# Score passes alternated with transposes, output projection in two halves, expert products moved to other slots

## The edit

Each of the first six score passes of a slot is followed by one transpose of probabilities (two more follow at the end); the first four passes of the second half are each followed by one chunk of an x or z transpose. The output projection's tiles 0 and 1 stand ahead of the first half, tiles 2 and 3 behind it, and the weighted values behind those. An expert product now stands right after the queries, in slots 5, 6, 7 and the next batch's slot 0. The x transposes move to slots 0 to 3, all turned tiles have one PSUM bank, and the statistics of two x tiles stand ahead of q_lo in slots 0 and 1. The second batch is unrolled, and the last three slots have functions of their own (`drain`).

```diff
+            def ff_tile(b, u):
+            if has(b)[2] and u > HALF and not (ends(b) and u - HALF - 1 in LATE_FF):
+                return b, u - HALF - 1
+            if u == 0 and has(b)[0] and not (isinstance(b, int) and b < 2):
+                return b - 1, TT - 1
...
+            def score_pass(u, half, i):
+                tt, n = i // 3, i % 3
+                toks = slice((2 * half + tt) * P, (2 * half + tt + 1) * P)
+                mm = pe.matmul(ps[:, SCORE, tt * W2:(tt + 1) * W2], (q_lo if n == 2 else q_hi)[:, toks],
+                               k_bd[:, 1 if n == 1 else 0, u, :], start=(n == 0), stop=(n == 2))
+                if i == 5:
+                    mm.then_inc(s_s_mm, 1)
+            def turn_prob(b, u, i):
+                e, t = i // TT, i % TT
+                mm = pe.transpose(ps[0:JN, prob_bank(b, u, e), t * P:(t + 1) * P],
+                                  prob[:, u % 2, 2 * t + e, :], ident[:])
+                if t == TT - 1:
+                    mm.then_inc(s_pt_mm, 1)
...
             def slot(b, u):                          # TensorE
...
                 three(ps[:, WORK, :], [(wq_hi[:, c, cols], wq_lo[:, c, cols], xt_hi[:, par, c, :], xt_lo[:, par, c, :])
                                        for c in range(DC)], True, True).then_inc(s_q_mm, 1)
...
+                if ff:
+                    feed_forward(*ff, VALUE)
+                if yv:
+                    project(b, u, [0, 1])
...
+                when(pe, s_masked, 2 * g)
+                when(pe, s_q_lo, g + 1)
                 if pv:
                     when(pe, s_prob, g - 1)
...
+                for i in range(2 * TT):
+                    if i < 6:
+                        score_pass(u, 0, i)
+                    if pv:
+                        if i == TT and ff:
+                            when(pe, s_res, TT * (ff[0] - 1) + ff[1] + 1)
+                        turn_prob(b, u, i)
                 if yv:
+                    project(b, u, [2, 3])
...
+                if pv:
+                    weigh_values(b, u)
...
+                when(pe, s_masked, 2 * g + 1)
+                for i in range(6):
+                    score_pass(u, 1, i)
+                    if xt is not None and i < DC:
+                        turn_x_chunk(xt, TURN, i)
+                    if zt is not None and i < DC:
+                        turn_z_chunk(zt, TURN, i)
...
             def slot(b, u):                          # VectorE
...
                 if prev and u == 3:
                     y_stats(b, [2, 3])
                     y_aggregate(b, [0, 1, 2, 3])
                     y_variance(b, [0, 1, 2, 3])
+                if zt is not None:
+                    y_gain(b, zt, row[:, zt, :])
+                for t in X_STATS.get(x_slot(b, u), []) if nxt else []:
                     x_stats(b + 1, t)
+                when(dve, s_q_hi, g + 1)
+                dve.tensor_tensor(q_lo[:], ps[:, WORK, :], q_hi[:].bitcast(F32), ALU.subtract).then_inc(s_q_lo, 1)
+                if xt is not None:
+                    x_norm(b + 1, xt)
+                if zt is not None:
+                    x1(b, zt, b)
+                    x1_stats(b, zt)
+                if ff:
+                    result(*ff, VALUE)
+                if zt is not None:
+                    z_shift(b, zt)
+                if sv and (ff or not pv):
+                    total(b, u)
...
+                unmask(b, u, 0)
...
+                if sv and pv and not ff:
+                    total(b, u)
...
+                if pv:
+                    attended_lo(b, u)
+                unmask(b, u, 1)
+                if xt is not None:
+                    x_lo(b + 1, xt, TURN)
+                if zt is not None:
+                    z_lo(b, zt, TURN)
+                when(dve, s_masked, 2 * g + 2)
+                dve.tensor_reduce(s_top[:], prob[:, u % 2, :, :], AX.X, ALU.max).then_inc(s_top_ok, 1)
```

More of the change, by code:

```diff
@@ L286, in last_unit, with prob_bank, value_bank @@
             return isinstance(b, int) and NU * b + u - lag == NU * B - 1
-        def turned_bank(b, u):
-            return SCORE if last_unit(b, u, 2) else WORK + 1
+        TURN, VALUE = WORK + 1, WORK + 2
+        def prob_bank(b, u, e):
+            if last_unit(b, u, 2):
+                return (SCORE, TURN)[e]
+            if isinstance(b, int) and b == B:
+                return (WORK, VALUE)[e]
+            return (TURN, VALUE)[e]
+        def value_bank(b, u):
+            return WORK if last_unit(b, u, 2) else VALUE
         def output_of(b, u, lag):
@@ L313, in splits_in, with run @@
             return []
[L315 to L320, removed]
+        def run(engine, slot, drain):
+            for b in range(2):
+                for u in range(NU):
+                    slot(b, u)
+            with engine.Fori(2, B - 1) as b:
                 for u in range(NU):
@@ L337, in unit_back, with x_tile, z_tile @@
             return there, (u - lag) % NU
-        X_STATS_A, X_STATS_B = {0: [0], 1: [2]}, {0: [1], 1: [3]}
-        X_NORM_A, X_NORM_B = {1: [0], 2: [2, 3]}, {1: [1]}
-        X_TURN_5, X_TURN_7 = {1: [0], 3: [3]}, {1: [1], 2: [2]}
+        X_STATS = {0: [0, 1], 1: [2, 3]}
+        def x_tile(b, u):
+            t = x_slot(b, u)
+            return t if has(b)[1] and 0 <= t < TT else None
+        def z_tile(b, u):
+            return u - HALF if has(b)[2] and u >= HALF else None
+        def ff_tile(b, u):
[3 more added lines that the diff above has]
+                return b - 1, TT - 1
+            return None
         ring = [("v", 0), ("x", 0), ("x", 1), ("v", 1), ("x", 2), ("x", 3), ("v", 2), ("v", 3)]
@@ L463, in batch @@
                         when(sp, s_out, 16 * (TT * (b - 1) + tiles))
+                        if ends(b):
+                            sp.wait_ge(s_x1, TT * b)
                     sp.dma_start(x_res[:], x_tok[bass.ds(b * N, N), :].rearrange("(t p) d -> p t d", p=P))\
@@ L485, in three, with turn_x_chunk @@
                 return mm
+            def turn_x_chunk(t, bank, c):
+                mm = pe.transpose(ps[:, bank, c * P:(c + 1) * P], xin[:, t, c * P:(c + 1) * P], ident[:])
+                if c == DC - 1:
+                    mm.then_inc(s_xt_mm, 1)
             def turn_x(b, t, bank):
@@ L490, in turn_x @@
                 for c in range(DC):
-                    mm = pe.transpose(ps[:, bank, c * P:(c + 1) * P], xin[:, t, c * P:(c + 1) * P], ident[:])
-                mm.then_inc(s_xt_mm, 1)
+                    turn_x_chunk(t, bank, c)
             def keys(j, chunks_of_k):
@@ L534, in _, with turn_z_chunk @@
             pe.wait_ge(s_w_lo, W_O)
[L536 to L541, removed]
+            def score_pass(u, half, i):
[11 more added lines that the diff above has]
+                    mm.then_inc(s_pt_mm, 1)
+            def turn_z_chunk(t, bank, c):
+                mm = pe.transpose(ps[:, bank, c * P:(c + 1) * P], zn[:, t % 2, c * P:(c + 1) * P], ident[:])
+                if c == DC - 1:
+                    mm.then_inc(s_zt_mm, 1)
             def turn_z(b, t, bank):
@@ L545, in turn_z @@
                 for c in range(DC):
-                    mm = pe.transpose(ps[:, bank, c * P:(c + 1) * P], zn[:, t % 2, c * P:(c + 1) * P], ident[:])
-                mm.then_inc(s_zt_mm, 1)
+                    turn_z_chunk(t, bank, c)
             def feed_forward(b, t, bank):
@@ L567, in weigh_values, with project @@
                     cols = slice(vu * P + e * DH, vu * P + (e + 1) * DH)
-                    mm = pe.matmul(ps[DH * e:DH * (e + 1), WORK + 1, :], v_sb[:, cols], p_t[:, e, :],
+                    mm = pe.matmul(ps[DH * e:DH * (e + 1), value_bank(b, u), :], v_sb[:, cols], p_t[:, e, :],
                                    start=True, stop=True)
                 mm.then_inc(s_pv_mm, 1)
+            def project(b, u, tiles):
+                g = b * NU + u
+                yu = (u - 3) % NU
+                o = output_of(b, u, 3)
+                for t in tiles:
+                    if yu == 0 and not (isinstance(b, int) and b == 0):
+                        when(pe, s_y, TT * (b - 1) + t + 1)
+                    toks = slice(t * P, (t + 1) * P)
+                    three(ps[:, t, :], [(o[0][:, toks], o[1][:, toks], wo_hi[:, yu, :], wo_lo[:, yu, :])],
+                          yu == 0, yu == NU - 1).then_inc(s_y_mm, 1)
@@ L572, in slot, with out_ready @@
+            def out_ready(b, u):
+                g = b * NU + u
+                when(pe, s_o_lo, g - 2)
+                if (u - 3) % 2 == 0 and not (isinstance(b, int) and b > 1):
+                    pe.wait_ge(s_w_lo, W_O + (u - 3) % NU // 2 + 1)
             def slot(b, u):
-                cur, nxt, prev = has(b)
                 g = b * NU + u
[L575 to L587, removed]
+                pv, _ = unit_back(b, u, 2)
+                yv, _ = unit_back(b, u, 3)
+                xt, zt, ff = x_tile(b, u), z_tile(b, u), ff_tile(b, u)
+                if u == 0:
+                    when(pe, s_xt_lo, TT * (b + 1))
```

(283 more changed lines are left out.)

14 lines of the change are left out of this document (4 added, 10 removed).

## The computation

```python
def block(x, ctx):                                     # per batch: x 512x512, ctx 77x384
    q = (layer_norm(layer_norm(x)) * g_norm) @ Wq      # 512x1024
    k, v = split(ctx @ Wkv)                            # null key and value appended: 78 columns
    attn = softmax(q_h @ k_h.T * 64**-0.5 + mask)      # per head h, 512x78
    y = concat_h(attn @ v_h) @ Wout                    # 512x512
    x1 = x + tanh(g_xattn) * layer_norm(y) * g_out
    z = layer_norm(x1)
    return x1 + tanh(g_ffn) * (z @ W[expert] + b[expert])   # expert = argmax(logits + gumbel)
```

## Baseline

| what | value |
|---|---|
| median of 3 runs | 752.82 us (750.21 to 754.03) |
| profiled execution | 750.78 us, span 749.0 us |
| TensorE busy | 735.3 us, 98% of the span |
| VectorE busy | 542.9 us, 72% |
| ScalarE, GpSimd busy | 303.5 us (41%), 269.2 us (36%) |
| TensorE clock granted | full in all 40 slices |
| chain that ended last | TensorE 89%, VectorE 6%, DMA 2% |
| TensorE's waits named in the trace | 10.1 us in all, none longer than 2.2 us |
| x statistics of one tile, at 372.92 us | 0.68 + 0.18 + 0.15 us in three VectorE operations |

### One profiled run, no edit

How to read it: one execution, slowest core, us unless ns; L and a number is a source line. 1 busy time by engine, 2 the same in 40 slices (tenths; PEclk the granted TensorE clock), 3 DMA queues, 4 the chain that set the end, 5 groups by cost and what they waited for, 6 DMA issues and landing times.

```text
span 749.0 us, 11690 instructions
## 1 busy us (share of the span) xinstructions
PE 735.3 (98%) x3958; PEld 580.7 (78%) x3958; DVE 542.9 (72%) x1022; ACT 303.5 (41%) x523; POOL 269.2 (36%) x247
## 2 busy tenths in 40 slices
PE   7999999999999999999999999999999999999996
PEld 7987777877877778777777787777777787778765
DVE  5957867986579766886579765887479855588465
ACT  7534453542344442543235442544335433444331
POOL 2113434343233432344233442344233532243313
PEclk9999999999999999999999999999999999999999
DMA  7954330201112002200122002110021002000201
GB/s 223 334 187 123 97 125 0 68 16 38 68 32 64 22 14 84 67 14 22 42 73 64 8 28 84 45 37 22 28 70 25 0 36 85 9 0 16 71 9 76
DMA packets 29247, 45.50 MB, mean 61 GB/s; under 512 B 10641, under 2 KB 10657, under 8 KB 29225
## 3 DMA queue, kind: packets, MB, share of 16 engines
q1 hardware_dynamic: 28933, 44.87, 18.1%
q0 software_dynamic: 288, 0.35, 0.2%
q10 hardware_dynamic: 4, 0.00, 0.0%
HBM read 31.77 MB, written 13.43 MB: 60 GB/s over the span
## 4 chain that ended last, share of the span: by engine, by line
PE 89%; DVE 6%; DMA 2%; ACT 1%; POOL 1%; issue 1%; SPq 0%; DVEq 0%; ACTq 0%
PE ps L482 24%; PE ps L484 23%; PE ps L483 23%; PE ps L568 9%; PE ps L602 7%; PE ps L491 2%; PE ps L546 2%; DMA stage<-in_L_xattn_Wkv 1%; DMA stage<-in_L_xattn_Wq 1%; POOL prob L1203 1%; DVE row L974 1%; DVE wv_lo L837 0%; DVE row L967 0%; DVE y_stat L1111 0%; DVE x_stat L851 0%
## 5 line engine op out<-in xcount | busy, mean ns | idle before, releaser
L1203 POOL TENSOR_TENSOR prob<-prob,s_top 128x624 f32<-128x624 f32 x63 | 93.3, 1481 | 295.1 <-DVE s_top L1101 295.1
L1212 POOL TENSOR_TENSOR prob<-prob,s_rcp 128x624 f32<-128x624 f32 x63 | 82.8, 1314 | 126.6 <-DVE s_rcp L1049 126.6
L778 ACT ACTIVATE q_hi<-ps 128x512 fp32r<-128x512 f32 x64 | 38.1, 596 | 164.2 <-PE ps L484 164.2
L482 PE MATMUL ps<-wo_hi,o_hi 128*128 128x512 f32 x252 | 104.3, 414 | 0.0
L482 PE MATMUL ps<-xt_hi,wq_hi 128*128 (+1 forms) x256 | 103.0, 403 | 0.1
L484 PE MATMUL ps<-xt_lo,wq_hi 128*128 (+1 forms) x256 | 100.4, 392 | 0.0
L483 PE MATMUL ps<-xt_hi,wq_lo 128*128 (+1 forms) x256 | 99.9, 390 | 0.0
L484 PE MATMUL ps<-wo_lo,o_hi 128*128 128x512 f32 x252 | 99.5, 395 | 0.0
L483 PE MATMUL ps<-wo_hi,o_lo 128*128 128x512 f32 x252 | 99.5, 395 | 0.0
L1012 DVE TENSOR_TENSOR prob<-ps,mask_bias 128x312 f32<-128x312 f32 x128 | 61.1, 477 | 38.0 <-PE ps L484 37.6
L1088 DVE TENSOR_TENSOR o_lo<-ps,o_hi 128x512 fp32r<-128x512 f32 x63 | 43.5, 690 | 42.4 <-ACT o_hi L808 42.4
(11 more groups left out here) (130 smaller groups left out, 1505.2 us busy)
## 6 DMA issues: line engine op xcount, KB each, us to landing
xin<-in_x SPq DMA_DIRECT2D x32, 256.0 KB, 3.0
x_res<-in_x SPq DMA_DIRECT2D x8, 1024.0 KB, 5.4
out<-row SPq DMA_DIRECT2D x30, 256.0 KB, 2.0
stage<-in_L_xattn_Wkv SPq DMA_DIRECT2D x6, 512.0 KB, 6.4
k_dram<-k_st SPq DMA_DIRECT2D x8, 308.0 KB, 4.9
k_raw<-k_dram SPq DMA_DIRECT2D x16, 154.0 KB, 2.7
v_sb<-v_dram SPq DMA_DIRECT2D x16, 154.0 KB
stage<-in_L_xattn_Wq SPq DMA_DIRECT2D x4, 512.0 KB, 5.4
```

The costliest lines, as they stand in the source:

```text
L482: pe.matmul(out_ap, a_hi, b_hi, start=(first and n == 0), stop=False)
L778: act.activation(q_hi[:], ps[:, WORK, :], ACT.Copy).then_inc(s_q_hi, 1)
L1203: pool.tensor_tensor(prob[:, i, :, :], prob[:, i, :, :], spread(s_top[:]), ALU.subtract)\
L1212: pool.tensor_tensor(prob[:, i, :, :], prob[:, i, :, :], spread(s_rcp[:]), ALU.mult)\
```

## Expected

The prediction took TensorE to bound the kernel where the change acts (98% busy, 89% of the chain of waits). It summed 752.8 − 15 (pairs) + 6 (plain stalls) + 15 (statistics ahead of q_lo) = 759 us, range 741 to 770.

## On the chip

Run time went up by 1.5%.

The changed kernel takes 763.01 us (median of 4 runs, 761.6 to 763.31) against 751.98 us of the kernel before beside it (4 runs): a ratio of 1.0147, 95% interval 1.0129 to 1.0165. Its profiled execution took 763.24 us, with a span of 761.1 us, 12.1 more than before.

The account below looks back on a forecast made before the run.

Parts of the forecast that it names:

- A score pass with a probability transpose costs 0.18 us in place of 0.22: First half of slots on TensorE: alternating saves 0.04 us a pair, six pairs in 63 units, 15 us in all.
- the x and z transposes gain nothing: Second half of slots: x and z transposes load 128 columns, so their pairs with score passes should save nothing.
- The reason: TensorE pairs: a score's 128-column load hides behind a transpose bound by streaming, the transpose's 78-column load behind a score.
- About 0.3 us of stall in slots without an expert product: Ahead of first scores: q_lo takes 1.51 us, six projection passes 1.39; with wake-up and unhidden load, some 20 slots, 6 us.
- The statistics ahead of q_lo in some 14 slots: VectorE: x or y statistics stand ahead of q_lo, behind an x_lo; estimated 1.1 us a slot, 15 us added.
- The sum of the stalls: Waits ahead of first scores: 6 us in slots without an expert product plus 15 us from statistics ahead of q_lo.
- The other side: If VectorE has q_lo ready in most slots, the pairs' gain stays, near 740 us; faster by over 0.5% given 0.28.

## Afterwards

### Why the prediction was right

The forecast was 759 us, slower than before; 763.0 was measured. The main cause: the first scores stand half an output projection earlier than before, and q_lo is not ready there. With the first scores made independent of q_lo (that part of the scores left out) the changed kernel took 737.3 us in place of 763.0, so this wait costs 25.7 us. Without the wait the alternation is worth 14.1 us: 751.4 us not alternated, 737.3 alternated. With neither the wait nor the alternation the kernel takes 751.4 us, the time of the kernel before (751.1 beside it), so nothing else of the change is left over. That TensorE bounds the kernel in these slots, that the alternation gains and that the wait costs more than it gains was forecast and held; the forecast took the wait too small, 21 us in place of 25.7.

- **A score pass with a probability transpose costs 0.18 us in place of 0.22, and the x and z transposes gain nothing (15 us in all).** The pair was right: 0.185 us in the trace. The terms were sized wrong in opposite directions. Without the wait for q_lo, a slot that has neither x nor z transposes takes 8.76 us alternated and 8.93 not (slot 1 of the last batch): 0.17, not 0.24. The first score's load was already hidden behind the projection, so only five loads were there to win, 5 × 0.035 = 0.175; 63 slots give 11 us. A slot with x transposes takes 9.09 against 9.33 us, 0.07 more of a gain, in 56 slots 4 us: pairs of a score pass and an x transpose start 0.20 apart, not 0.22. That the 15 us came so near the measured 14.1 is luck, by these two errors together.
- **The reason: a score's weight load hides behind the transpose, and a transpose's shorter load behind the score.** In part shown. Score passes in a row, each with a load of 128 columns, start 0.11 us apart, but the second only 0.07 behind the first, whose load stood under the projection. Transposes in a row start 0.11 apart too, with 78 columns to load (probabilities) as with 128 (x and z), so their spacing is not set by the load. A pair takes 0.185, about 0.11 + 0.07. The Trainium skill ("TensorE: Matmul & The Clock Gate", section "LDWEIGHTS (loading the stationary operand)") puts a load at its columns divided by 1.2, in ns; by that, 107 ns for 128 columns and 65 for 78 are estimates. The trace agrees for 128 columns, with score passes 0.11 us apart; a load of 78 columns by itself no run here shows. What the reason does not explain: with x transposes, whose load is as long as a score's, a pair should still take 0.22 and takes 0.20. No run shows why.
- **About 0.3 us of stall in slots without an expert product.** Right: with the statistics moved behind q_lo, the gap in such a slot of a middle batch is 0.17 to 0.18 us and the unhidden load 0.11. In the first two batches and the last it is a little more, 0.28 and 0.08.
- **The statistics ahead of q_lo in some 14 slots, 1.1 us each.** Right in kind and nearly in size: 1.03 + 0.11 in slot 1 and 0.72 to 0.76 + 0.11 in slot 3 of a middle batch. Moving them behind q_lo gave back 10.4 us (752.6 in place of 763.0), of which 8.4 are shorter gaps in the traces; the forecast's share above the plain 0.3 us was 14 × 0.8 = 11.
- **The sum of the stalls, 21 us.** Taking the wait away gave back 25.7, and the trace of the changed kernel has 24 in its slots. In a middle batch it has 2.6 us, where the forecast comes to 2.8 (two slots at 1.1 and two at 0.3). The excess lies in the first two batches, which the sum did not look at: 8.8 us in ten slots. In slot 0 of the second batch, which has no expert product yet, a weight split and two x statistics stood ahead of q_lo and the gap is 2.78 us; in slot 3 of the first batch it is 1.59. No run changed these two slots alone. What the profiled executions with and without the wait differ by beyond these 24 us is no wait for q_lo: 1.5 us ahead of the first slot, and 1.6 at the end, where the clock of the changed kernel fell.
- **The other side, about 740 us if VectorE has q_lo in time.** That state exists, at 737.3 us, but only with q_lo off the path. VectorE's better order alone comes to 752.6 us, equal to the kernel before within 0.35%; some 15 us of stall ahead of first scores are left in its trace. Whether the alternation with the whole projection left ahead of the scores comes near 737 us was not tested.

### What to carry to other kernels

Work between a product and its consumer on the bounding engine is not only work: it also covers the other engines' latency, and moving a part of it forward or back opens a wait, here 1.5 us of ScalarE and VectorE under 1.39 us of matmuls. Before moving such work, add up the chain (producer's end to the operand's end) against what is left between, and look at what stands ahead of the operand in the other engine's queue. Alternating small matmuls that wait for their weight load with others that do not paid here (0.22 to 0.185 us a pair, 14.1 us in all), but count only the loads that were not hidden already.

### What the runs showed of the hardware

- The view of waits saw 13.8 us of TensorE's 24: gaps of 0.17 to 0.28 us lie wholly or mostly under the modelled ends of matmuls (0.17 us), so count from start to start. TensorE was "96% busy" with 24 us of stall.
- The granted clock fell for a few microseconds in the three profiled executions that have the long waits, and stayed full in the two without them; that the waits are the cause is not shown. Over all executions its mean is 0.995 to 0.998 in the changed kernel and 0.995 to 1.000 with the wait taken away. In the run with VectorE's order changed, the first scores waited 2.81 us in slot 0 of the second batch (in each line: the stretch, its length, then busy time and count of TensorE, its weight loads, VectorE, ScalarE and GpSimd, and the granted clock ahead of the last two numbers):

```profile
119.50:122.58 3.08, 0.44 (x2) 0.03 (x1) 2.94 (x9) 0.00 (x0) 2.41 (x3) 1.00 0.00 0
...
124.00:126.00 2.00, 2.00 (x7) 1.63 (x6) 1.03 (x2) 1.42 (x3) 0.00 (x0) 0.50 0.00 0
126.00:128.00 2.00, 2.00 (x6) 0.32 (x5) 0.46 (x2) 0.00 (x0) 1.23 (x1) 0.65 0.00 0
128.00:130.00 2.00, 2.00 (x16) 1.85 (x15) 1.17 (x3) 1.20 (x2) 0.00 (x0) 1.00 0.00 0
```

  From 124 to 126 us the clock is 0.50, the lower of the two levels (1.2 GHz), and projection passes start 0.43 us apart in place of 0.23. That slot took 13.56 us against 12.00 in the changed kernel, which had as long a gap there (the scores start at 124.28, 3.01 behind the projection's last pass) and kept the full clock; its own fall came among the last transposes and expert products, where TensorE had been idle for 1.42 us just before. In its profiled execution the kernel before has an idle stretch of 1.4 us at the same place and kept the full clock. From the changed kernel, the gap and the fall:

```profile
121.27 0.40 PE L512 MATMUL ps<-wo_lo,o_hi 128*128 128x512 f32 x1
124.28 0.31 PE L572 MATMUL ps<-k_bd,q_hi 128*128 128x156 f32 x1 [2.62 <-DVE q_lo L1124]
```

```profile
752.00:754.00 2.00, 2.00 (x6) 1.60 (x5) 0.00 (x0) 0.00 (x0) 0.00 (x0) 0.50 0.26 96
```

  Such a fall costs about 1.5 us of one execution, so a few tenths of a per cent in these comparisons hang on whether one comes.
